# Recurrence and expert layer on one core: unit 0 in round 8, y rows on ScalarE, 71 units, two-row bias, mean-free output projection

**Profiler page.** The page is one execution under the profiler, slowest core; times in us unless marked ns, Lnnn a source line. Parts: engine busy times, 40 slices in busy tenths (PEclk is TensorE's granted clock), DMA queues, the critical chain, the costliest instruction groups (busy, mean ns, idle before and its releaser), DMA issues.

```text
span 578.7 us, 14359 instructions
## 1 busy us (share of the span) xinstructions
PE 492.5 (85%) x3794; PEld 453.6 (78%) x3794; DVE 456.3 (79%) x1807; ACT 347.0 (60%) x979; POOL 337.8 (58%) x342
## 2 busy tenths in 40 slices
PE   1577777649888898789999989999999999899892
PEld 1255555538777787789999989989999999899891
DVE  4698668767889889799888787777677787988885
ACT  2699878656667676566654445545545566555541
POOL 4233237773556655467767105777877747757762
PEclk9988978757989999889999999999999999999997
DMA  9605546565735654366878733333433323245434
GB/s 196 140 2 181 165 122 220 178 223 189 257 137 203 216 188 158 114 220 225 279 263 291 220 115 97 105 89 95 112 88 104 104 66 101 76 142 143 115 97 136
DMA packets 65601, 89.32 MB, mean 154 GB/s; under 512 B 8937, under 2 KB 39922, under 8 KB 65522
## 3 DMA queue, kind: packets, MB, share of 16 engines
q1 hardware_dynamic: 57330, 71.55, 39.6%
q0 software_dynamic: 8192, 16.86, 10.1%
HBM read 28.52 MB, written 59.85 MB: 153 GB/s over the span
## 4 chain that ended last, share of the span: by engine, by line
PE 51%; DVE 23%; ACT 12%; issue 8%; POOL 2%; DVEq 1%; ACTq 1%; POOLq 0%
PE ps L689 15%; PE ps L661 10%; PE ps L663 9%; PE ps L662 9%; DVE w_lo L1139 4%; DVE drive L1216 4%; ACT hid L929 2%; ACT act_m L901 2%; PE ps L650 2%; ACT w_hi L922 2%; DVE hidT L1115 2%; PE ps L790 2%; DVE X L1294 1%; ACT tmp L980 1%; POOL x_sorted L552 1%
## 5 line engine op out<-in xcount | busy, mean ns | idle before, releaser
L661 PE MATMUL ps<-xeT_hi,w_hi 128*128 128x256 f32 x576 | 179.1, 311 | 27.7 <-DVE w_lo L1139 13.4
L552 POOL DMA_INDIRECT x_sorted<-xr,pos x128 | 130.2, 1018 | 58.8 <-issue 34.5
L663 PE MATMUL ps<-xeT_hi,w_lo 128*128 128x256 f32 x576 | 164.3, 285 | 0.0
L662 PE MATMUL ps<-xeT_lo,w_hi 128*128 128x256 f32 x576 | 164.1, 285 | 0.0
L689 PE MATMUL ps<-Wd,hidT 128*128 x1152 | 154.3, 277 | 0.2
L689 PEld LDWEIGHTS ps<-Wd,hidT 128*128 128x128 f32 x1152 | 142.2, 193 | 1.8 <-issue 0.9
L661 PEld LDWEIGHTS ps<-xeT_hi,w_hi 128*128 128x128 f32 x576 | 111.0, 193 | 32.7 <-issue 23.0
L901 ACT ACTIVATE act_m<-ps 128x512 f32<-128x512 f32 x144 | 85.7, 595 | 76.3 <-PE ps L663 74.6
L1115 DVE TENSOR_TENSOR hidT<-act_m,ps 128x512 f32<-128x512 f32 x144 | 98.4, 683 | 39.7 <-ACT act_m L901 33.1
L1139 DVE TENSOR_TENSOR w_lo<-W,w_hi 128x512 fp32r<-128x512 f32 x144 | 108.2, 751 | 23.3 <-ACT w_hi L922 18.9
L662 PEld LDWEIGHTS ps<-xeT_lo,w_hi 128*128 128x128 f32 x576 | 111.2, 193 | 0.0
(11 more groups left out here) (160 smaller groups left out, 716.3 us busy)
## 6 DMA issues: line engine op xcount, KB each, us to landing
y_sorted<-zero SPq DMA_DIRECT2D x64, 512.0 KB, 4.7
stage_in<-x_sorted SPq DMA_DIRECT2D x72, 129.0 KB
y_sorted<-y_out SPq DMA_DIRECT2D x72, 128.0 KB
X<-in_L_attn_x_dram SPq DMA_DIRECT2D x16, 256.0 KB, 7.3
out_dram<-H SPq DMA_DIRECT2D x32, 128.0 KB
stage_in<-in_L_ffn_wg_dram SPq DMA_DIRECT2D x8, 256.0 KB
stage_in<-in_L_ffn_wu_dram SPq DMA_DIRECT2D x8, 256.0 KB
stage_in<-in_L_ffn_wd_dram SPq DMA_DIRECT2D x8, 256.0 KB
```

What stands on the lines that cost most here:

```text
L552: pool.indirect_dma_start(out=x_sorted, out_offset=bass.IndirectOffsetOnAxis(ap=pos[:, w, GT * g + k:GT * g + k + 1], axis=0), in_=xr[:, g ...
L661: pe.matmul(acc, hi, xeT_hi[:, m // 2 % 2, :], start=True, stop=False)
L662: pe.matmul(acc, hi, xeT_lo[:, m // 2 % 2, :], start=False, stop=False)
L663: last = pe.matmul(acc, lo, xeT_hi[:, m // 2 % 2, :], start=False, stop=True)
```

**Timings so far.**

- time, median of 3 runs: 582.68 us (580.28 to 584.36)
- profiled execution: its time, its span: 580.63 us, 578.7 us
- PE busy, share of the span: 492.5 us, 85%
- DVE / ACT / POOL busy: 456.3 / 347.0 / 337.8 us
- 140 to 260 us (rounds with the recurrence and units): PE, DVE, ACT busy: 104.5, 103.4, 79.6 of 120 us
- 340 to 520 us (units alone): PE, DVE, ACT busy: 175.3, 138.5, 99.5 of 180 us
- 130 to 300 us, mean of one: output bn_stats L1302, its bn_aggr L1316, y rows on DVE L1146: 287, 152, 416 ns
- 130 to 300 us, mean of one: normalized output tile on ACT L980, residual add on DVE L1294, bias matmul L787: 460, 420, 475 ns

**Task.**

```python
def attn(x, A, B_w, Wo, bo):
    Bx = einsum('bsi,ni->bsn', x, B_w)
    def step(state, bx_t):
        state = tanh(exp(-minimum(A, 10.0)) * state + bx_t)
        return state, state
    h = scan(step, 0, Bx over s)                 # 256 steps, one after the other
    return einsum('bsn,on->bso', h, Wo) + bo

def ffn(x, gate_w, wg, wu, wd):
    top_v, top_i = top_k(x_flat @ gate_w.T, 2)
    probs = softmax(top_v)
    # for every expert e:  acc += combine[e] * ((silu(x @ wg[e].T) * (x @ wu[e].T)) @ wd[e].T)

x = x + layernorm(attn(layernorm(x)))
x = x + layernorm(ffn(layernorm(x)))
```

**Patch.** It does six things. (1) Unit 0 is started in the third quarter of round 8; each later unit of the rounds stands one unit earlier in the program, and 27 units instead of 26 precede the stage of units alone. The first table is made half a round to a round earlier for it. (2) The y rows are scaled on ScalarE, two instructions a unit, ahead of the unit's other work there, instead of one on VectorE. (3) 71 units run instead of 72; the rows of the 72nd are written with zeros at the end. (4) The bias of the output projection is a product over two rows (high and low part) in one matmul instead of two matmuls over one row. (5) Wo is multiplied with the centring matrix and the bias has its mean taken off, so that the output has mean zero; its variance comes from four ScalarE squares with accumulated sums in place of VectorE's four bn_stats and four bn_aggr, and the normalization and residual add are four VectorE instructions from PSUM in place of four on ScalarE and two on VectorE. (6) At the end, powers, squares and statistics of the last groups stand at other places.

```diff
     MT = 2 * NTOK // UR + E
+    MU = MT - 1
...
-    R0, UPR = 9, 2
+    R0, UPR = 8, 2
+    AHEAD_OF = UPR * R0 + 1
...
-            return UPR * (c - R0) + q // 2 if c >= R0 else None
+            n = UPR * c + q // 2 - AHEAD_OF
+            return n if n >= 0 else None
...
-        FIRST_ALONE = UPR * (NG + LAST - R0)
+        FIRST_ALONE = UPR * (NG + LAST) - AHEAD_OF
...
-            pe.transpose(ps[:, 0, P:2 * P], small_w[:, 1, :], ident[:])
+            pe.matmul(ps[:, 0, P:2 * P], small_w[:, 1, :], centre[:], start=True, stop=True)
...
                 turn(turn_of(c, 0), 0)
                 if valid(c - 1):
 
                     pe.wait_ge(h_ok, TPT * GT * c)
-                    wait_for(pe, o_n, GT * (c - 2))
-                    for h in range(2):
-                        pe.matmul(tiles4(ps, 3 - u), ones_r[:], bo_parts[:, h:h + 1, :].broadcast_to([1, GT, D]),
-                                  start=h == 0, stop=False)
+                    wait_for(pe, x1_ok, GT * (c - 2))
+                    pe.matmul(tiles4(ps, 3 - u), ones_r[:], bo_parts[:].broadcast_to([2, GT, D]), start=True, stop=False)
...
+            def y_copy(n):
+                if unit_exists(n):
+                    act.wait_ge(y_mm, n + 1)
+                    wait_for(act, y_st[n % YB], 16 * (n // YB))
+                    for a in range(2):
+                        last = act.activation(y_out[:, n % YB, a * D:(a + 1) * D], ps[:, y_bank(n), a * D:(a + 1) * D],
+                                              ACT.Copy, scale=xe[:, n % XB, a, PROB:PROB + 1])
+                    last.then_inc(y_ok, 1)
...
                         if part == 0:
+                            if half == 0:
+                                y_copy(n - 2)
                             part_high(2 * n + half + 1)
...
-                def o_norm(k):
-
-                    if valid(c - 2):
+                def o_square(k):
+
+                    if valid(c - 1):
                         if k == 0:
-                            act.wait_ge(nm_ok, c - 1)
-                            wait_for(act, x1_ok, 2 * (c - 3))
-                        act.activation(tmp[:, u, k * P:(k + 1) * P], ps[:, 2 + u, k * P:(k + 1) * P], ACT.Identity,
-                                       bias=nmr[:, 1 - u, k:k + 1], scale=rs[:, 1 - u, k:k + 1]).then_inc(o_n, 1)
+                            act.wait_ge(o_mm, c)
+                            wait_for(act, vo_ok, c - 2)
+                        wait_for(act, o_sq, GT * (c - 2) + k - GT + 1)
+                        act.activation(tmp[:, u, k * P:(k + 1) * P], ps[:, 3 - u, k * P:(k + 1) * P], ACT.Square,
+                                       accum_out=osq[:, u, k:k + 1]).then_inc(o_sq, 1)
...
-            for n in range(FIRST_ALONE, MT):
+            for n in range(FIRST_ALONE, TURNS):
+                y_copy(n - 2)
                 xe_high(n + 1)
                 part_high(2 * n + 1)
                 silu(2 * n)
...
+                if n == MU - 1:
+                    squares(NG - 2)
...
-            def y_copy(n):
-                if unit_exists(n):
-                    dve.wait_ge(y_mm, n + 1)
-                    wait_for(dve, y_st[n % YB], 16 * (n // YB))
-                    dve.tensor_tensor(y_out[:, n % YB, :].rearrange("p (a d) -> p a d", a=2),
-                                      ps[:, y_bank(n), 0:2 * D].rearrange("p (a d) -> p a d", a=2),
-                                      xe[:, n % XB, :, PROB:PROB + 1].broadcast_to([P, 2, D]), ALU.mult
-                                      ).then_inc(y_ok, 1)
...
-                def add_x(h):
+                def add_x(k):
 
                     if valid(c - 2):
-                        dve.wait_ge(o_n, GT * (c - 2) + 2 * h + 2)
-                        rows_x = X[:, GT * (c - 2) + 2 * h:GT * (c - 2) + 2 * h + 2, :]
-                        dve.tensor_tensor(rows_x, rows_x, tiles4(tmp, u)[:, 2 * h:2 * h + 2, :],
-                                          ALU.add).then_inc(x1_ok, 1)
-
-                def o_stats(k):
-
-                    if valid(c - 1):
                         if k == 0:
-                            wait_apart(dve, const_ok, (o_mm, c))
-                        dve.bn_stats(st[:, u, k, :], ps[:, 3 - u, k * P:(k + 1) * P]).then_inc(o_st, 1)
+                            dve.wait_ge(rs_ok, c - 1)
+                        j = GT * (c - 2) + k
+                        dve.scalar_tensor_tensor(out=X[:, j, :], in0=ps[:, 2 + u, k * P:(k + 1) * P],
+                                                 scalar=rs[:, 1 - u, k:k + 1], in1=X[:, j, :], op0=ALU.mult,
+                                                 op1=ALU.add).then_inc(x1_ok, 1)
...
+                        dve.wait_ge(o_sq, GT * (c - 1))
+                        dve.tensor_scalar(ve[:, 1 - u, 0:GT], osq[:, 1 - u, :], 1.0 / D, EPS, ALU.mult, ALU.add
+                                          ).then_inc(vo_ok, 1)
...
+                if n == MU:
+                    dve.wait_ge(mixed, NG - 1)
+                    spread_one(NG - 2)
```

More of the change, by code:

```diff
@@ L86, in build @@
         assert FIRST[f + 1] <= 4 * COUNTED[f] - 7 and FIRST[f + 1] % PACK == 0
-        assert UPR * (COUNTED[f + 1] + 6 - R0) <= FIRST[f + 1]
+        assert UPR * (COUNTED[f + 1] + 6) - AHEAD_OF <= FIRST[f + 1]
     STARTED = (10, 12, 14, 15, NG)
@@ L96, in build @@
     assert all(c >= STEP_COUNT[h] + 4 for c, h in COUNTS_AT.items()) and len(COUNTS_AT) == NS
-    SQUARES_AT = (50, 52, 54, 56, 58, 62, 67)
-    FINISH_AT = (58, 60, 62, 64, 66, 69)
+    SQUARES_AT = (50, 52, 54, 56, 58, 62, 65)
+    FINISH_AT = (57, 59, 61, 63, 65, 67, 69)
     TAILS_AT = 28
-    OUT_AT = (64, 66, 68, 70, 74, 77)
+    OUT_AT = (63, 65, 67, 69, 71, 73, 76)
     ALONE_MIX = (10, 12, 14, 15)
-    POWERS = {9: (0, 1), 10: (2, 3), 11: (4,), 13: (5,), NG - 1: (6,)}
+    POWERS = {9: (0, 1), 10: (2, 3), 11: (4,), 13: (5,), 14: (6,)}
     def done_by(g):
@@ L113, in build @@
     assert all(m >= n + XB for m, n in zip(OUT_AT, FINISH_AT))
+    assert MU - 1 >= done_by(NG - 2)
     RW, PROB = D + 1, D
@@ L155, in build @@
         a_col = sb("a_col", [P, 1])
-        bo_row = sb("bo_row", [1, D])
-        bo_parts = sb("bo_parts", [1, 2, D], F32R)
-        ones_r = sb("ones_r", [1, P], F32R)
+        bo_sum = sb("bo_sum", [2, 1])
+        bo_row, bo_low = sb("bo_row", [2, D]), sb("bo_low", [2, D])
+        bo_high, bo_parts = sb("bo_high", [2, D], F32R), sb("bo_parts", [2, 1, D], F32R)
+        ones_r = sb("ones_r", [2, P], F32R)
         BwT, WoT = sb("BwT", [P, P]), sb("WoT", [P, P])
@@ L186, in build @@
         mv = sb("mv", [P, 2, 2 * GT, 2])
+        osq = sb("osq", [P, 2, GT])
         ve = sb("ve", [P, 2, 2 * GT])
@@ L235, in build @@
         u_ok, h_ok = sem("u_ok"), sem("h_ok")
-        o_mm, o_st, o_mv, o_n, x1_ok = (sem("o_" + n) for n in ("mm", "st", "mv", "n", "x1"))
-        ve_ok, rs_ok, nm_ok = sem("ve_ok"), sem("rs_ok"), sem("nm_ok")
+        o_mm, o_sq, x1_ok = (sem("o_" + n) for n in ("mm", "sq", "x1"))
+        vo_ok, ve_ok, rs_ok, nm_ok = sem("vo_ok"), sem("ve_ok"), sem("rs_ok"), sem("nm_ok")
         l2_st, l2_mv, l2_x, l2_t, l2_xT, rows_ok = (sem("l2_" + n) for n in ("st", "mv", "x", "t", "xT", "rows"))
@@ L290, in unit_exists @@
         def unit_exists(n):
-            return not isinstance(n, int) or 0 <= n < MT
+            return not isinstance(n, int) or 0 <= n < MU
         def in_rounds(eng, body):
@@ L348, in table_at @@
             return None
-        TURNS = MT + 2
-        FIRST_ALONE = UPR * (NG + LAST - R0)
+        TURNS = MU + 2
+        FIRST_ALONE = UPR * (NG + LAST) - AHEAD_OF
         def gate_bank(m):
@@ L376, in _ @@
                     sp.dma_start(gate_in[:], gate_w).then_inc(small_in, 16)
-                    sp.dma_start(bo_row[:], bo.rearrange("(a d) -> a d", a=1)).then_inc(small_in, 16)
+                    sp.dma_start(bo_row[:], bo.rearrange("(a d) -> a d", a=1).broadcast_to([2, D])).then_inc(small_in, 16)
                     sp.dma_start(a_col[:], A.rearrange("(d a) -> d a", a=1)).then_inc(small_in, 16)
@@ L470, in _ @@
             sp.wait_ge(w_t, NW)
-            for n in range(MT):
+            for n in range(MU):
                 if n >= XB:
@@ L482, in _ @@
                     store_out(OUT_AT.index(n))
-            for n in range(MT, MT + XB):
+            for n in range(MU, MU + XB):
                 store_rows(n - XB)
+                if n == MU + XB - 1:
+                    sp.dma_start(y_sorted[ROWS - UR:ROWS, :].rearrange("(p a) d -> p (a d)", a=2), zero[:, 0:2 * D]
+                                 ).then_inc(y_st[MU % YB], 16)
                 if n in OUT_AT:
@@ L559, in in_round @@
                     a, b = (0 if valid(c - 2) else GT), (2 * GT if valid(c - 3) else GT)
-                    pool.wait_ge(ve_ok, c - 1)
-                    wait_for(pool, o_n, GT * min(c - 3, NG))
+                    pool.wait_ge(vo_ok, min(c - 1, NG))
+                    wait_for(pool, ve_ok, c - 2)
```

(118 more changed lines are left out.)

7 lines of the change are left out of this document (3 added, 4 removed).

**After the run.** Change in run time: +1.6%.

The changed kernel takes 591.94 us (median of four runs, 590.31 to 595.32) against 581.71 us for the kernel before. The ratio of the two is 1.0156, with a 95% interval of 1.0116 to 1.0196: by this ratio the change makes the kernel slower by about 1.6% (the two medians themselves stand 1.8% apart). The profiled execution took 591.28 us, its span is 588.6 us (before: 578.7).

A forecast was written before the change was run, and what follows sets the result against it. TensorE was taken to set the pace in units alone (4.87 us each), with no engine full in the rounds; -1.9 (moved unit) - 3.5 (dropped unit) - 3.2 (rounds) + 2.2 (y rows) = -6.4 us, or 576.3 us, range 568 to 583.

The forecast's parts named there:

- their price: Units alone: the y pair ahead of xeT_hi and w_hi on ScalarE loses 0.05 us for each of 44 units, 2.2 us.
- the forecast of -6.4 us: Whole kernel: the sum -1.9 - 3.5 - 3.2 + 2.2 us, giving 576.3 us.
- units alone, without the next row: Stage of units alone: y rows on ScalarE lose 0.05 us in each of 44 units, +2.2 us.
- rounds 9 to 21: Rounds with the recurrence: less VectorE work and one bias matmul fewer gain 0.4 us in each of eight rounds, 3.2 us.
- two units fewer alone, with unit 0 in round 8 and the end: Alone stage, 46 to 44 units: moved unit gains 1.9 us net, dropped unit 3.5 us.
- The slack of w_lo: Units alone: w_lo ends at 404.43 and its matmul starts at 404.75, read as 0.32 us of slack.
- strongest way to the other side: Units alone: y pair delays w_lo 0.6 us, 0.3 past the slack in 44 units, 13 us; kernel 587 us; no separate chance.
- a relief in the rounds: Rounds: VectorE loses statistics, aggregates and y products, about 2.3 us busy time a round; 3.2 us gain expected over eight rounds.
- a cost of 3 us there: Round 8: computing the moved unit costs 3 us against 4.87 us off the alone stage, net gain 1.9 us.
- the dropped unit's gain: End of kernel: GpSimd's last gather must still land before VectorE's add, so 3.5 us counted, less than 4.87.

**Why the prediction was wrong.**

The prediction said 576.3 us, faster, and the kernel takes 591.94 us, slower. The main cause is the y rows on ScalarE. They alone, put into the kernel before, made it 14.4 us slower (598.52 against 584.09 us). Put back on VectorE, with the rest of the change kept, they made the changed kernel about 13.1 us faster (580.12 against an estimated 593.2 us on the same chip). The step that failed is their price: 2.2 us in the stage of units alone, and nothing in the rounds, where they were counted inside a gain.

In the traces the forecast of -6.4 us stands against +9.9 us:

| part | forecast, us | measured, us |
|---|---|---|
| units alone, without the next row | +2.2 | +11.9 |
| one unit with a stall behind SyncE's zeroing | not in the sum | +6.4 |
| rounds 9 to 21 | -3.2 | +1.3 |
| two units fewer alone, with unit 0 in round 8 and the end | -5.4 | -9.8 |

**The slack of w_lo was read 0.15 us too large.** In a unit alone ScalarE makes w_hi, the high part of the weights, then VectorE makes w_lo, the low part, then TensorE multiplies. The y rows stand ahead of w_hi. The prediction took 0.32 us of slack between the end of w_lo at 404.43 us and the start of its matmul at 404.75, and 0.05 us of loss for each of 44 units. The handing over itself takes 0.15 us: in the changed kernel, where the matmul does wait, it starts 0.15 us after w_lo ends. So the slack was 0.17 us, w_lo came 0.30 us later, and the unit became 0.12 to 0.13 us longer: 4.87 to 5.00 us. Over the last 40 units that is 5.0 us (201.9 against 196.9 us with GpSimd's adds cut short in both kernels). The prediction's own strongest way to the other side, a delay of 0.3 us past the slack in every unit, for 587 us, had the right place and more than twice this size.

**A third engine was left out.** The sum had no GpSimd term in the stage of units alone. While GpSimd adds the gathered rows (1.28 us), a w_lo on VectorE does not finish: 2.12 us instead of 0.69. The Trainium skill's page "SBUF — State Buffer", in the section on SBUF's two separate sides, says that GpSimd and VectorE share one pair of ports, which an instruction holds to its end, and that a VectorE instruction with two inputs in SBUF contends with a GpSimd instruction that reads SBUF. By that rule the trace agrees: w_lo and the final normalization with its residual add, both tensors in SBUF, were held (the latter 1.38 us instead of 0.35); y_out, xeT_lo and hidT, one input in PSUM, kept their 0.42 and 0.69 us under an add. On one point the records differ: the page gives the pair to the instruction that starts first, and in these hits w_lo's record starts first, and yet w_lo is the one that lasts longer.

This was in the kernel before, too, and cost it 6.5 us over the last 40 units. Of its 15 adds ten met a w_lo; four of these cost nothing, three 0.6 to 0.7 us, three 1.3 to 1.7 us. In the changed kernel the w_lo of a unit's first half has no slack, and an add that falls on it costs 1.44 us. Moreover two units of 4.99 us and one hit make 11.43 us, which is how far apart GpSimd's adds then lie (402.83, 414.26, 425.69 us): each hit puts the next add on the next but one unit's w_lo again. Seven hits in a row stand in units 40 to 52. The adds cost the changed kernel 13.4 us, 6.9 us more than before. That the hits are what the adds cost is shown, since without them the long w_lo are gone; that this sum of times is what keeps the two in step is read from the rows, and no run changed the spacing alone.

**The y rows were counted as a relief in the rounds.** The forecast was a gain of 3.2 us, all parts together, mostly from VectorE's work. The rounds take 192.7 us for 191.4. The y rows on ScalarE cost 6.0 us there (192.7 against 186.7 us with them on VectorE, granted clock 0.99 in both). What they do shows in the waits: VectorE waits 13.6 us for w_hi in 150 to 255 us, and 6.9 us without them, and TensorE has a new wait of 2.2 us for the y rows. That it is their place ahead of w_hi, and not the added work on ScalarE, is argued and not shown: no run put them behind w_hi. The relief was also added up too high: by the means that were at hand, VectorE's statistics, aggregates and y products less two adds make 1.7 us a round, not 2.3.

With the y rows left on VectorE the rounds take 186.7 us against 191.4 before, a gain of 4.7 us. Whose it is stays open: the mean-free projection, the one bias matmul (mean 496 ns, where each of the two before had 475), the shifted unit, or the clock, none of which was run by itself. TensorE's granted clock was 0.95 in these rounds before and 0.99 with the change, and its busy time fell from 174.5 to 168.1 us for about the same number of matmuls. A part of that belongs to the moved unit: before, TensorE stood 6.3 us ahead of unit 0's first matmul and went into round 9 at the lower clock (granted clock 0.79 in 131.6 to 149 us, against 1.00 in 132.8 to 150.3 us of the changed kernel).

**The moved unit's side effect was not looked for.** The prediction gave unit 0 in round 8 a cost of 3 us there and took the stage behind it as unchanged. But SyncE's zeroing of the experts' last rows is fixed to unit 28, which now comes one unit earlier than the scatter it waits for. The store of y rows behind it is late, TensorE stands 4.3 us in one wait, and then works 6.9 us at half its clock. With the zeroing one unit later that unit fell from 12.16 to 5.78 us, and the kernel with its y rows on VectorE from 580.12 to 574.39 us. It is the second cause, 4 to 6 us, and it is independent of the engine that makes the y rows: with them on VectorE TensorE stood there for 5.7 us.

**The two units were right, and hidden.** The two units that left the stage alone were worth 11.2 us there, and unit 0 put the first transpose of round 9 only 1.2 us later (132.83 against 131.60 us), less than the 3 us of the prediction, though this place varies by 3 us between executions. With both causes of the loss removed the kernel takes 574.39 us, 9.7 us below before. That this lies near the 576.3 us of the prediction is no confirmation of it: this kernel has no y rows on ScalarE and another order of the zeroing.

**The end.** The prediction capped the dropped unit's gain at 3.5 of 4.87 us by GpSimd's last gather. The binding is as said: the last add now waits for that gather (580.51 us, 1.6 us after its issue ended), where before it came 6.0 us after. The size depends on the rest: from the first transpose of the 71st unit, the last that both kernels have, to the end it is 28.9 us before, 23.7 us in the changed kernel (5.2 us less) and 26.0 us with both causes of the loss removed (2.9 us less), where the last add stands 4.5 us waiting for the gather.

**What to carry to other kernels.**

Work that leaves a busy engine is only won if the engine that gets it does not put it ahead of something that others wait for: look at what stands behind it in that engine's program, not at busy shares (ScalarE was busy for 60% of the span; the move cost 13 to 14 us). Slack between a producer's end and its consumer's start includes the handing over (0.15 us here), and a step whose slack falls to zero makes every later disturbance count in full. When a unit is moved forward, all waits that are tied to a unit's number move with it; check which of them wait for something that did not move. Where TensorE stands for some microseconds, look at its granted clock behind the wait as well: here a wait of 4.3 us cost 6.4.

**What was not expected of the hardware.**

- A GpSimd tensor add from SBUF holds a VectorE instruction with two SBUF inputs until past the add's end: w_lo lasted 2.12 to 2.15 us instead of 0.69 (seven in a row), and ended 0.56 us after the add did. In these cases w_lo's record starts 0.28 to 0.31 us before the add's (in the kernel before once 0.54 us, 382.75 against 383.29), and yet it was w_lo that was held. Whether the add's record starts late is open.
- Two loops that run on different engines can fall into step through such a hold: units of 4.98 to 5.00 and 6.41 to 6.46 us by turns, in time with adds 11.43 us apart, for seven rounds of it. With the adds cut to 0.20 us all these units took 4.98 to 5.01 us, and the adds lay 10.1 to 10.7 us apart.
- Behind the wait of 4.3 us TensorE's granted clock was 0.51 for 6.9 us, and a matmul was recorded with 0.42 us instead of 0.28.
